# First sweep of a four-layer graph network: ring of twelve blocks, every fourth lookup, side work in front of single blocks

**Profile.** The page is one execution under the profiler, slowest core; times in us unless marked ns, Lnnn a source line. Parts: engine busy times, 40 slices in busy tenths (PEclk is TensorE's granted clock), DMA queues, the critical chain, the costliest instruction groups (busy, mean ns, idle before and its releaser), DMA issues. The chain is left out here.

```text
span 6538.9 us, 93788 instructions
## 1 busy us (share of the span) xinstructions
PE 4735.8 (72%) x25732; PEld 2377.5 (36%) x25732; DVE 4160.4 (64%) x5449; ACT 1041.1 (16%) x2570; POOL 4169.5 (64%) x4319
## 2 busy tenths in 40 slices
PE   4686576677765888875888875677777365999996
PEld 2343243344433444433444432222222252333332
DVE  6888875677764777754777752444443785666664
ACT  0000001000002222212222211111111221222221
POOL 5565643777765766636766633777777136777776
PEclk9888787788876888986888875555555585555555
DMA  5454231344433444424444424445454492444443
GB/s 114 113 154 120 82 103 49 80 86 90 87 71 92 112 107 109 112 65 101 110 110 112 111 66 120 119 120 132 127 130 120 117 292 72 111 110 110 111 110 85
DMA packets 813391, 709.50 MB, mean 109 GB/s; under 512 B 327091, under 2 KB 708038, under 8 KB 809036
## 3 DMA queue, kind: packets, MB, share of 16 engines
q1 hardware_dynamic: 370760, 307.07, 18.0%
q0 software_dynamic: 163392, 179.39, 15.0%
q10 hardware_dynamic: 279092, 221.24, 10.3%
HBM read 458.15 MB, written 248.73 MB: 108 GB/s over the span
## 5 line engine op out<-in xcount | busy, mean ns | idle before, releaser
L716 POOL DMA_INDIRECT G<-tab_d,idx x1616 | 1548.8, 958 | 520.5 <-issue 488.1
L998 POOL DMA_INDIRECT G<-tab_d,idx x1152 | 1147.0, 996 | 651.6 <-issue 407.8
L1198 POOL DMA_INDIRECT G<-tab_d,idx x1216 | 1154.2, 949 | 566.1 <-issue 358.3
L1069 DVE TENSOR_SCALAR work<-ps,node_no 125x1024 bf16<-125x1024 int16 x1450 | 974.7, 740 | 345.2 <-PE ps L1014 342.6
L1281 DVE TENSOR_SCALAR work<-ps,node_no 125x1024 bf16<-125x1024 int16 x1250 | 836.1, 742 | 301.3 <-PE ps L1213 282.8
L1213 PE MATMUL ps<-work,PB 125*64 125x512 bf16 x7500 | 883.2, 400 | 0.0
L813 DVE TENSOR_TENSOR work<-ps,work 76x512 f32<-76x512 f32 (+1 forms) x404 | 276.7, 685 | 629.5 <-PE ps L740 597.4
L740 PE MATMUL ps<-ident,G 128*76 128x128 f32 (+1 forms) x1616 | 418.6, 414 | 334.4 <-DMA G<-tab_d,idx 259.5
L1014 PE MATMUL ps<-work,node_tiles 125*64 125x512 bf16 x4950 | 594.3, 405 | 0.0
L1213 PEld LDWEIGHTS ps<-work,PB 125*64 125x64 bf16 x7500 | 433.5, 116 | 441.7 <-issue 91.5
L791 DVE TENSOR_TENSOR_SCAN work<-hold,work,ps 76x512 f32<-76x512 bf16 (+1 forms) x404 | 509.5, 1261 | 41.9 <-PE ps L728 28.9
(11 more groups left out here) (297 smaller groups left out, 4728.3 us busy)
## 6 DMA issues: line engine op xcount, KB each, us to landing
scan_d<-O ACTq DMA_DIRECT2D x505, 256.0 KB
G<-tab_d,idx POOLq DMA_INDIRECT x3984
work<-spread_d SPq DMA_DIRECT2D x404, 152.0 KB
hold<-hold_d SPq DMA_DIRECT2D x404, 128.0 KB
PC<-norm_d SPq DMA_DIRECT2D x68, 512.0 KB
spread_d<-PC ACTq DMA_DIRECT2D x28, 1152.0 KB
msg_d<-G ACTq DMA_DIRECT2D x202, 128.0 KB, 2.3
G<-msg_d SPq DMA_DIRECT2D x101, 256.0 KB, 7.3
```

What stands on the lines that cost most here:

```text
L716: g.indirect_dma_start(G[:, u, c, 0:width], None, table, bass.IndirectOffsetOnAxis(ap=idx[:, u // GRP, q:q + 1], axis=0)).then_inc(gathere ...
L998: g.indirect_dma_start(GP[:, slot(u), c, h, :], None, table, bass.IndirectOffsetOnAxis(ap=idx[:, u // 2 % 3, q:q + 1], axis=0)).then_inc(g ...
L1069: ins = v.tensor_scalar(onehot[:, c % OHR, k, :], src_ps.bitcast(I16), node_no[0:NP, n:n + 1], None, ALU.is_equal)
L1198: g.indirect_dma_start(GP[:, slot(u), c, h, :], None, table, bass.IndirectOffsetOnAxis(ap=idx[:, u // 2 % 3, q:q + 1], axis=0)).then_inc(g ...
```

**Timings so far.**

| what | before |
|---|---|
| median of 3 runs (lowest, highest) | 6535.97 us (6527.93, 6537.67) |
| profiled execution: time, span | 6540.61 us, 6538.9 us |
| busy over the span: PE, DVE, ACT, POOL | 72%, 64%, 16%, 64% |
| mean granted TensorE clock | 0.707 |
| first gather of the first sweep begins | 48.41 us |
| first gather of the second sweep begins | 1145.12 us |
| DVE side work on 104 x 4096 in the first sweep: two-operand pass (L396, L398, L424, L426, L430) | 5 x 4.4 us |
| the same: scan (L209, L227) | 2 x 8.7 and 2 x 8.8 us |
| the same: reciprocal (L429); two reductions (L400, L401) | 25.8 us; 2 x 4.4 us |
| DVE on counting rows (L332) | 25 x 1.08 us |

**Task.**

```python
edge_index = jnp.stack([src, dst])
h = jnp.maximum(_layernorm(x, axis=-1), 0.0)
x = x + _L0_gnn_ref(h, edge_index, ...)               # twice x + segment_sum(x[src], dst): the two plain sweeps
h = jnp.maximum(_layernorm(x, axis=-1), 0.0)
x = x + _L1_gnn_ref(h, ..., edge_index, edge_type_4)  # needs norm below
...
def rgcn_conv(x, W, root, b, src, dst, etype):
    H = jnp.einsum('nd,rde->rne', x, W)
    msg = H[etype, src]
    seg = etype * N_NODES + dst
    deg = jax.ops.segment_sum(jnp.ones((src.shape[0],), x.dtype), seg, num_segments=R * N_NODES)
    norm = jnp.where(deg > 0, 1.0 / jnp.maximum(deg, 1.0), 0.0)
    msg = msg * norm[seg][:, None]
    agg = jax.ops.segment_sum(msg, dst, num_segments=N_NODES)
    return agg + x @ root + b
```

**Patch.** The first sweep gets the ring of twelve and looks up every fourth pair, as the second has it. The key of a side function is now the number of the block it stands in front of, not of the turn; turns with side work are written out, the others stay loops. Counting of rows is cut into five pieces. Loading of the pieces, their flags, the counting of relations and the norms move to the second sweep, cut into pieces in front of single blocks; the passes that make the norms are cut into quarters. The second sweep takes its bf16 pieces from `node_pieces`, as PB is in use. In other sweeps only the keys change. The diff, cut to its core:

```diff
-        carries = [0]
-        def scan_pieces(v, dst, flag, flag_min, val, op0, op1, rest, back):
...
+        def scan_alone(v, dst, flag, flag_min, val, op0, op1, rest, back):
...
             L.step(v, v.tensor_tensor_scan(dst[:, w], flag[:, w], val[:, w], rest, op0, op1))
             L.step(v, v.tensor_copy(scol[:, 0:1], dst[:, far:far + 1]))
             L.step(v, v.tensor_copy(scol[:, 1:2], flag_min))
-            c = carries[0] = carries[0] + 1
             v.sem_inc(carry_req, 1)
+        def scan_carries(v, c, op0, op1, rest, back):
+            L = dve_line
             v.wait_ge(carry_row, c)
             L.step(v, v.tensor_copy(srow[:, 0, 0:PQ], ps[4][0:1, 0:PQ]))
             L.step(v, v.tensor_copy(srow[:, 1, 0:PQ], ps[4][0:1, PQ:2 * PQ]))
...
+            sp.wait_ge(ends_out, 16)
+            sp.dma_start(start, ends_d[0:N].rearrange("(p k) -> p k", p=NP)).then_inc(ends_in, 16)
+        def load_pieces(sp):
+            sp.wait_ge(split_act, 6)
             dx = A["dst_ext"]
             for t in range(4):
                 q = slice(t * PCS, (t + 1) * PCS)
                 for j, tile in ((1, PA), (0, PB), (2, PC)):
                     sp.dma_start(tile[q, 0:PL].bitcast(I32), dx[j:j + EP].rearrange("(i f) -> i f", i=PCS)
                                  ).then_inc(pieces_in, 16)
-            sp.wait_ge(ends_out, 16)
-            sp.dma_start(start, ends_d[0:N].rearrange("(p k) -> p k", p=NP)).then_inc(ends_in, 16)
...
-        def piece_flags(v):
+        def flag_prev(v):
+            v.wait_ge(pieces_in, 16 * 12)
+            dve_line.step(v, v.tensor_tensor(same_prev[:, :], pa.bitcast(I32), pb.bitcast(I32), ALU.is_equal))
+            v.sem_inc(onehot_at, 1)
+        def flag_next(v):
             L = dve_line
-            v.wait_ge(pieces_in, 16 * 12)
-            L.step(v, v.tensor_tensor(same_prev[:, :], pa.bitcast(I32), pb.bitcast(I32), ALU.is_equal))
-            v.sem_inc(onehot_at, 1)
             L.step(v, v.tensor_tensor(same_next[:, :], pa.bitcast(I32), pc.bitcast(I32), ALU.is_equal))
             L.step(v, v.tensor_scalar(last_of_run[:, :], same_next[:, :], -1.0, 1.0, ALU.mult, ALU.add))
...
-        def count_kinds(v):
+        QL = PL // 4
+        forth, back_ = (ALU.mult, ALU.add, 0.0, False), (ALU.mult, ALU.add, 0.0, True)
+        def mark_kinds(v):
             v.wait_ge(kinds_in, 64)
             dve_line.step(v, v.tensor_scalar(pa, pb.bitcast(I32), small[0:PQ, 6, 2:3], None, ALU.is_equal))
-            scan_pieces(v, pb, same_prev, small[0:PQ, 6, 0:1], pa, ALU.mult, ALU.add, 0.0, False)
+        def count_kinds(v):
+            scan_alone(v, pb, same_prev, small[0:PQ, 6, 0:1], pa, *forth)
+        def carry_counts(v):
+            scan_carries(v, 1, *forth)
+        def whole_counts(v):
+            scan_whole(v, 1, pb, same_prev, pa, ALU.mult, ALU.add, False)
+        def last_counts(v):
+            dve_line.step(v, v.tensor_tensor(pb, pb, last_of_run[:, :], ALU.mult))
         def spread_counts(v):
-            L = dve_line
-            L.step(v, v.tensor_tensor(pb, pb, last_of_run[:, :], ALU.mult))
-            scan_pieces(v, pc, same_next, small[0:PQ, 6, 1:2], pb, ALU.mult, ALU.add, 0.0, True)
-            L.step(v, v.tensor_tensor(pc, pc, pa, ALU.mult))
+            scan_alone(v, pc, same_next, small[0:PQ, 6, 1:2], pb, *back_)
+        def carry_spread(v):
+            scan_carries(v, 2, *back_)
+        def whole_spread(v):
+            scan_whole(v, 2, pc, same_next, pb, ALU.mult, ALU.add, True)
+        def own_counts(v):
+            dve_line.step(v, v.tensor_tensor(pc, pc, pa, ALU.mult))
             v.sem_inc(kinds_up, 1)
-            L.step(v, v.tensor_scalar(pb, pc, 1.0, None, ALU.max))
-            L.step(v, v.reciprocal(pb, pb))
-            L.step(v, v.tensor_tensor(pa, pa, pb, ALU.mult))
-            v.sem_inc(norms_up, 1)
+        def kind_norms(j):
+            def weigh(v):
+                L = dve_line
+                w = slice(j * QL, (j + 1) * QL)
+                L.step(v, v.tensor_scalar(pb[:, w], pc[:, w], 1.0, None, ALU.max))
+                L.step(v, v.reciprocal(pb[:, w], pb[:, w]))
+                L.step(v, v.tensor_tensor(pa[:, w], pa[:, w], pb[:, w], ALU.mult))
+                v.sem_inc(norms_up, 1)
+            return weigh
         def store_norms(sp):
-            sp.wait_ge(norms_up, 1)
+            sp.wait_ge(norms_up, 4)
             sp.dma_start(norm_d.rearrange("t (i f) -> (t i) f", i=PCS), pa).then_inc(idx_out, 16)
...
         first_side = {
-            "sync": {1: load_types, 4: store_indices, 7: exchange_ends, 9: load_kinds, 13: store_norms},
-            "scalar": {t: zero_fill(t) for t in range(1, TURNS)},
-            "gpsimd": {1: node_numbers, 4: gather_rows},
-            "tensor": {10: lambda pe: carry_pe(pe, 1, False), 12: lambda pe: carry_pe(pe, 2, True),
-                       14: lambda pe: edge_major_pe(pe, pc, fold, {0: 1})},
-            "vector": {2: count_rows, 6: find_ends, 8: lambda v: (index_runs(v), piece_flags(v)), 10: count_kinds,
-                       12: spread_counts, 15: norms},
+            "sync": {6: load_types, 24: store_indices, 50: exchange_ends},
+            "scalar": {6 * t: zero_fill(t) for t in range(1, TURNS)},
+            "gpsimd": {6: node_numbers, 33: gather_rows},
+            "vector": {12: count_types, 13: number_rows, 14: count_rows(0, 5), 15: count_rows(5, 10), 16: count_rows(10, 15),
+                       17: count_rows(15, 20), 18: count_rows(20, NK), 19: row_numbers, 40: compare_rows, 41: find_ends,
+                       60: index_runs},
         }
+        second_sync = {4: load_pieces, 28: load_kinds, 74: store_norms}
+        second_tensor = {33: lambda pe: carry_rows(pe, 1), 37: lambda pe: carry_cols(pe, 1, False),
+                         44: lambda pe: carry_rows(pe, 2), 48: lambda pe: carry_cols(pe, 2, True)}
+        second_tensor.update({54 + 2 * j: (lambda j: lambda pe: edge_major_pe(pe, pc, fold, {0: 1}, j, 4))(j) for j in range(4)})
+        second_vector = {17: flag_prev, 19: flag_next, 21: all_same, 30: mark_kinds, 31: count_kinds, 35: carry_counts,
+                         39: whole_counts, 41: last_counts, 42: spread_counts, 46: carry_spread, 50: whole_spread, 52: own_counts,
+                         54: kind_norms(0), 56: kind_norms(1), 58: kind_norms(2), 60: kind_norms(3), 84: norms}
...
             side = side or {}
             turns, tail = divmod(count, per)
-            for u in range(per):
-                body(0, u, per)
-            cuts = sorted({1, turns, *side})
-            for lo, hi in zip(cuts, cuts[1:]):
-                if lo in side:
-                    side[lo](eng)
-                with eng.Fori(lo, hi) as i:
+            def written_out(i, n, left):
+                for u in range(n):
+                    if i * per + u in side:
+                        side[i * per + u](eng)
+                    body(i, u, left(u))
+            written_out(0, per, lambda u: per)
+            busy = {b // per for b in side}
+            i = 1
+            while i < turns:
+                if i in busy:
+                    written_out(i, per, lambda u: per)
+                    i += 1
+                    continue
+                end = min([b for b in busy if b > i] + [turns])
+                with eng.Fori(i, end) as n:
                     for u in range(per):
-                        body(i, u, per)
-            for u in range(tail):
-                body(turns, u, tail - 1 - u)
+                        body(n, u, per)
+                i = end
+            written_out(turns, tail, lambda u: tail - 1 - u)
...
-        sweep_pairs(tab_d, A["src_pair"], BODY // 2, side=first_side, look=hn, every=3, pieces=node_pieces)
+        sweep_pairs(tab_d, A["src_pair"], BODY, side=first_side, look=hn, every=4, pieces=node_pieces)
...
-        sweep_pairs(tab_d, A["src_pair"], BODY, look=hn, every=4, pieces=spare_pieces, side={
-            "gpsimd": {1: gather_rules}, "tensor": {2: turn_weights, 4: multiply_weights},
-            "vector": {1: relation_means, 3: copy_weights, 5: copy_products}})
+        sweep_pairs(tab_d, A["src_pair"], BODY, look=hn, every=4, pieces=node_pieces, side={
+            "sync": second_sync, "gpsimd": {2: gather_rules},
+            "tensor": {4: turn_weights, 8: multiply_weights, **second_tensor},
+            "vector": {2: relation_means, 6: copy_weights, 10: copy_products, **second_vector}})
...
```

More of the change, by code:

```diff
@@ L224, in scan_pieces, with scan_whole @@
             v.sem_inc(carry_back, 1)
+        def scan_whole(v, c, dst, flag, val, op0, op1, back):
+            L = dve_line
+            w = slice(None, None, -1) if back else slice(None)
             v.wait_ge(carry_col, c)
@@ L227, in scan_pieces, with carry_rows @@
             L.step(v, v.tensor_tensor_scan(dst[:, w], flag[:, w], val[:, w], scol[:, 2:3], op0, op1))
-        def carry_pe(pe, c, back):
+        def carry_rows(pe, c):
             pe.wait_ge(carry_req, c)
```

(50 more changed lines are left out.)

**Effect.** Run time went down by 1.4%.

| what | before | after |
|---|---|---|
| median | 6536.82 us (4 runs) | 6440.15 us (4 runs, 6437.24 to 6451.67) |
| ratio, 95% interval | | 0.9857 [0.9845, 0.9868] |
| profiled execution: time, span | 6540.61, 6538.9 us | 6438.40, 6436.7 us |
| mean granted TensorE clock | 0.707 | 0.698 |
| first sweep, until the next stage's first gather | 1085.2 us | 876.9 us |

The kernel is 1.4% faster. The first sweep ends 208.3 us earlier, the second takes 108.7 us longer; the sum, 99.6 us, is nearly all of the 102.2 us between the two profiled executions.

A forecast was written before the change was run, and what follows sets the result against it. The prediction took DVE to bound the first sweep before the change and POOL after it, and POOL's issue of gathers to bound the second: 6536 - 218 + 57 + 12 = 6387 us, between 6335 and 6440.

The forecast's parts named there:

- 218 were forecast: First sweep: becomes bound by POOL's 633 gathers (791 us), so the next stage starts at about 867 instead of 1085.16 us.
- 69 were forecast: Second sweep: gets longer by 57 us of gathers stopped beside DVE's passes and scans and 12 us of colliding piece loads.
- The main cause of the gain: First sweep: bound by DVE; with every fourth block looked up, DVE needs about 650 us and POOL's 791 us bounds it.
- the prediction's way to be slower: First sweep stays near its old pace, second pays DVE's 110 us and its collisions: about 6650 us; chance of slower 0.03.
- about 110 us of DVE work moves there, in pieces that a ring of twelve can hide from DVE's side: Second sweep: takes over about 110 us of DVE side work, hidden by the ring; only stopped gathers and load collisions cost time.
- about 650 us with the waits: First sweep: DVE's 25 lookups and 101 scans, about 591 us, or about 650 with waits between matching and TensorE.
- 57 us of stopped gathers: Second sweep: five DVE passes of 4.4 us and four scans of 8.7 us stop POOL's gathers, costing about 57 us.
- 12 us for the piece loads: Second sweep: 5 MB of piece loads collide with the gathers that bound the sweep, estimated at 12 us more.

**Why the prediction was right in kind and 53 us short.**

The forecast was 6387 us, with a range up to 6440; measured were 6440.15 us. The first sweep of the change, which makes the gain, ends 208.3 us earlier; 218 were forecast. The second, which pays for it, takes 108.7 us longer; 69 were forecast. The main cause of the outcome lies in the second: its consumer (TensorE, which turns and looks up blocks, and DVE, which matches and scans them) needs 28.8 to 30.3 us for a four (four blocks, one of them looked up), as long as POOL needs to fetch, and so cannot make up what side work costs it.

**The main cause of the gain held.** The first sweep was bound by its consumer: POOL waited 208.3 us for TensorE there, and 0.3 us after the change. With every third lookup put back, in a ring of twelve, the kernel took 6505.4 us, and with the old ring of six as well 6496.7 us, against 6440.2 us for the change. So fewer lookups carry about 56 to 65 us of the gain; the longer ring, with every third lookup, none that can be measured. The remaining 40 us against before (6496.7 against 6536.8 us) come with the side work moved and cut up: 143 us off the first sweep (1085.2 to 941.9 us) for about 105 us put on the second. What cutting the side work up is worth by itself was not run; as moving it is worth nothing (next paragraph), most of the 40 us may be due to it, which is not shown. That the zero fill and the written-out code hold the first sweep near its old pace, the prediction's way to be slower, did not happen: it ended at 876.9 us instead of 1085.2.

**The move of the counts is neutral.** With ring and lookups kept, but the counts put back into the first sweep in small pieces, the kernel took 6430.6 us. As a ratio to the kernel before that is 0.9848 (interval 0.9831 to 0.9864), and the change has 0.9857 (0.9845 to 0.9868).

**The step that failed: "about 110 us of DVE work moves there, in pieces that a ring of twelve can hide from DVE's side".** The prediction took 25 lookups and 101 scans as about 650 us with the waits. That is 26 us for a four against POOL's 30, and on it rests that the consumer catches up after each piece. That sum had no loop in it. The order of DVE's program put two matches between the scans that a lookup waits for, so a four took 28.8 to 30.3 us even where no side pass stood. The ring let POOL run ahead, but nothing brought the consumer back: POOL's wait at the end of the second sweep rose from 21.1 to 63.2 us. With one scan moved ahead of one match in each four and all work kept, a four without passes took 25 to 26 us, that wait fell to 19.1 us, the second sweep took 63.6 us longer than before instead of 108.7, and the kernel took 6379.6 us. That is the catching-up that the forecast had assumed.

**A term right in size and wrong in effect: 57 us of stopped gathers.** The prediction charged POOL for gathers that stop while DVE combines two operands in SBUF. The stops were there, 54.4 us by the trace. With the side passes replaced by reductions of equal length, which stop no gather, they vanished (2.7 us) and the time stayed at 6450.3 us. The second sweep of the change was bound by its consumer, and what it paid was DVE's time: without the passes it took 71.8 us less, and the kernel 6368.4 us.

**A term mis-sized: 12 us for the piece loads.** The prediction gave no row for it. The loads cost the consumer about 29 us: its first four took 73.5 us instead of 43.8, still 72.9 us in the kernel without the passes, and 44.7 us in the kernel that loads the pieces in the first sweep.

**How the second sweep's price adds up.** Forecast 57 + 12 = 69 us; measured 108.7, of which 71.8 went with the passes and about 29 with the loads. Of the other 8, some 6 stand in the four from block 80 (36.7 us without the passes, 30.4 before), where DVE still finishes the norms.

**What to carry to other kernels.**

Before calling a stage bound by one engine and another's time free, measure the pace of the other side as a loop, from the rows of a stretch where it is behind, and not as a sum of busy times: here the two paces were 29 to 30 and 30 us for four blocks, and with two equal bounds the second sweep had no room for side work on either side. A long ring hides a burst only if the slower side then has slack to catch up; the wait at the stage's end shows whether it did. Where an engine's in-order program puts work that is not urgent in front of what another engine waits for, exchange the two first: here one such exchange took the kernel from 6440.2 to 6379.6 us, about 1%, with the same work.

**What the runs showed of the hardware.**

DVE's scans over two operands in SBUF and its products of two such operands hold up indirect gathers issued by POOL: 8.31 us beside a scan of 8.67 us, 4.61 us beside a product of 4.40 us. Reductions of 4.4 us each do not (0.95 us a gather), nor does the reciprocal of 25.75 us, beside which ten gathers ran at 0.95 us. Nor do the matches with their source in PSUM, 741 ns each.

The Trainium skill, "SBUF — State Buffer", section "Who interferes with whom", says that a reduction never contends with GpSimd on trn2; this case's trace agrees (0.95 us). The same section says that a VectorE instruction with two SBUF inputs contends with a GpSimd instruction that reads SBUF, and infers that a `tensor_tensor` does not hold up the building of descriptors; here a gather took 4.61 us beside such a product, and the measurement decides for these indirect gathers. Whether the building of descriptors stops, or the reading of the gather's offsets, which lie in SBUF, no run tells.

Behind the 5 MB of piece loads, issued in a burst of 6 us, TensorE waited 26.35 us for a gather, while POOL went on issuing at 1.25 us until it waited 15.2 us for the next index load. Without piece loads in that sweep its first four blocks took 44.7 us, with them 72.9 us.
